# A two-layer transformer kernel: the rotation by even and odd blocks, row maxima by halves, and three transfers moved

## The diff under test

In layer 1 the columns of the q and k weights are permuted on the host, so that one block of 128 rows holds the even elements of 8 heads and the next the odd ones; the second product and its weights are gone, VectorE reads the partner's block instead, and the buffers of the rotation grow from 2 to 4. The store puts the rows back, in three transfers for one. The rows of zeros that experts' inputs are scattered into are written in 8 parts during projection 0 in place of once in the routing. Half of the expert weights are issued by GpSimd in place of SyncE. In attention, even and odd maxima have places of their own, the values lag by 2 groups, not 3, the maxima's spread over the unit changes, and the second of two mask matmuls (the first, for odd heads) covers 64 columns, not 128.

```diff
-        rest_ = [sb(f"rest{u}", [P, CH]) for u in range(2)]
+        rest_ = [sb(f"rest{u}", [P, CH]) for u in range(NR)]
...
-        NQ = 2 if L else 4
+        NQ = 4
...
-                sp.dma_start(ws[:, :, :], T.wqks_dram.rearrange("(k p) n -> p k n", p=P)).then_inc(w_in, 16)
...
+                    if L:
+                        dst = T.qk_dram[batch(c)][blk // KD][:, :, token(c):token(c) + CH]\
+                            .rearrange("s (h a d) t -> s a h d t", a=2, d=DH // 2)
+                        for i in range(3):
+                            sp.dma_start(dst[i, blk % KD], sp_[n % NSP][:, i, :]).then_inc(sp_out[n % NSP], 16)
+                        return
...
-                    dve.wait_ge(projected, n + 1)
-                    if n >= 2:
-                        dve.wait_ge(low, n - 1)
+                    dve.wait_ge(projected, n // 2 + 1)
+                    if n >= NR:
+                        dve.wait_ge(low, n - NR + 1)
+                    other = n ^ 1
...
-                    dve.scalar_tensor_tensor(t2_[n % 2][:, :], psW[n % NQ][:, :], bqk[:, 1, blk:blk + 1],
+                    dve.scalar_tensor_tensor(t2_[n % NR][:, :], psQ[other % NQ][:, :], bqk[:, blk ^ 1:(blk ^ 1) + 1],
...
+                    if L == 0:
+                        lo, end = (SLOT0 + 2) * c // NE, (SLOT0 + 2) * (c + 1) // NE
+                        pool.dma_start(T.sorted_dram[0].rearrange("(s p) d -> p s d", p=P)[:, lo:end, :],
+                                       bc(T.zero[:, :], 1, end - lo)).then_inc(T.cleared[0], 16)
...
-                    if L:
-                        for k in range(KD):
-                            m = pe.matmul(psW[n % NQ][:, :], ws[:, k, blk * P:blk * P + P], xT[c % 2][:, k, :],
-                                          start=(k == 0), stop=(k == KD - 1))
-                    m.then_inc(projected, 1)
+                    if n % 2 or L == 0:
+                        m.then_inc(projected, 1)
...
-            if L == 0:
-                @block.gpsimd
-                def _(pool):
-                    pool.dma_start(T.sorted_dram[0].rearrange("(s p) d -> p s d", p=P),
-                                   bc(T.zero[:, :], 1, SLOT0 + 2)).then_inc(T.cleared[0], 16)
...
-                load_expert_weights(T, sp, range(NE // 2, NE))
...
+            @block.gpsimd
+            def _(pool):
+                load_expert_weights(T, pool, range(NE // 2, NE))
...
-AHEAD_AT = HG * 70
-AHEAD_FROM = HG * 64
-LAG = 3
-ORDER = '* 0m 1m * 0n 1n 2m * 3m 2n 3n * V *'.split()
+AHEAD_AT = HG * 75
+AHEAD_FROM = HG * 60
+LAG = 2
+ORDER = '0m odd 0n odd 1m odd 2m 1n 2n 3m even 3n even V even'.split()
...
-                                    x = pe.matmul(bank[:, w - P:w], T.half_id[side, part, :],
-                                                  T.half_mask[side, part, :], start=False, stop=(part == 1))
+                                    x = pe.matmul(bank[:, w - P + 64 * (part ^ h % 2):w], T.half_id[side, part, :],
+                                                  T.half_mask[side, part, 64 * (part ^ h % 2):P], start=False,
+                                                  stop=(part == 1))
```

More of the change, by code:

```diff
@@ L87, in rotary_tables @@
     f = np.arange(S, dtype=np.float32)[:, None] * inv[None, :].astype(np.float32)
-    row = np.arange(P) % DH
-    lay = lambda a: a.astype(np.float32).T[row // 2]
-    return lay(np.cos(f)), lay(np.sin(f)) * np.where(row % 2, 1, -1).astype(np.float32)[:, None]
+    lay = lambda a: a.astype(np.float32).T[np.arange(P) % (DH // 2)]
+    return lay(np.cos(f)), lay(np.sin(f))
 class Core:
@@ L179, in norm_project @@
     NSP = 4 if L else 3
+    NR = 4 if L else 2
+    SPO = 48 if L else 16
     with ExitStack() as st:
@@ L222, in norm_project @@
         if L:
-            ws = sb("ws", [P, KD, 2 * D])
-            bqk = sb("bqk", [P, 2, NBLK])
+            bqk = sb("bqk", [P, NBLK])
             bv = sb("bv", [P, D])
@@ L227, in norm_project @@
             sinT = sb("sin", [P, S])
-            t2_ = [sb(f"t2{u}", [P, CH]) for u in range(2)]
+            t2_ = [sb(f"t2{u}", [P, CH]) for u in range(NR)]
             sq = [sb(f"sq{u}", [P, D]) for u in range(2)]
-            psW = [ps(f"psW{i}", CH) for i in range(NQ)]
             tab_in = sem("tab_in")
@@ L256, in _ @@
                 if L:
-                    sp.dma_start(ws[:, :, :], T.wqks_dram.rearrange("(k p) n -> p k n", p=P)).then_inc(w_in, 16)
-                    sp.dma_start(bqk[:, :, :], T.bqk_dram).then_inc(tab_in, 16)
+                    sp.dma_start(bqk[:, :], T.bqk_dram).then_inc(tab_in, 16)
                     sp.dma_start(cosT[:, :], T.cos_dram).then_inc(tab_in, 16)
@@ L293, in _ @@
                 for i in range(NSP):
-                    sp.wait_ge(sp_out[i], 16 * len(range(i, NBLK * NCK, NSP)))
+                    sp.wait_ge(sp_out[i], SPO * len(range(i, NBLK * NCK, NSP)))
                 for u in range(2):
@@ L331, in turn @@
                     tok = slice(token(c), token(c) + CH)
-                    dve.wait_ge(projected, n + 1)
-                    if n >= 2:
-                        dve.wait_ge(low, n - 1)
-                    dve.scalar_tensor_tensor(rest_[n % 2][:, :], psQ[n % NQ][:, :], bqk[:, 0, blk:blk + 1],
+                    dve.wait_ge(projected, n // 2 + 1)
+                    if n >= NR:
+                        dve.wait_ge(low, n - NR + 1)
+                    other = n ^ 1
+                    dve.scalar_tensor_tensor(rest_[n % NR][:, :], psQ[n % NQ][:, :], bqk[:, blk:blk + 1],
                                              cosT[:, tok], ALU.add, ALU.mult)
-                    dve.scalar_tensor_tensor(t2_[n % 2][:, :], psW[n % NQ][:, :], bqk[:, 1, blk:blk + 1],
+                    dve.scalar_tensor_tensor(t2_[n % NR][:, :], psQ[other % NQ][:, :], bqk[:, blk ^ 1:(blk ^ 1) + 1],
                                              sinT[:, tok], ALU.add, ALU.mult).then_inc(turned, 1)
@@ L343, in remainder @@
                     if L:
-                        dve.tensor_tensor(rest_[n % 2][:, :], rest_[n % 2][:, :], sp_[n % NSP][:, 0, :],
+                        dve.tensor_tensor(rest_[n % NR][:, :], rest_[n % NR][:, :], sp_[n % NSP][:, 0, :],
                                           ALU.subtract).then_inc(rest, 1)
                         return
-                    if n >= 2:
-                        dve.wait_ge(low, n - 1)
-                    dve.tensor_tensor(rest_[n % 2][:, :], psQ[n % NQ][:, :], sp_[n % NSP][:, 0, :],
+                    if n >= NR:
+                        dve.wait_ge(low, n - NR + 1)
+                    dve.tensor_tensor(rest_[n % NR][:, :], psQ[n % NQ][:, :], sp_[n % NSP][:, 0, :],
                                       ALU.subtract).then_inc(rest, 1)
@@ L408, in lowest @@
                     pool.wait_ge(mid, n + 1)
-                    pool.tensor_tensor(sp_[n % NSP][:, 2, :], rest_[n % 2][:, :], sp_[n % NSP][:, 1, :],
+                    pool.tensor_tensor(sp_[n % NSP][:, 2, :], rest_[n % NR][:, :], sp_[n % NSP][:, 1, :],
                                        ALU.subtract).then_inc(low, 1)
@@ L418, in _ @@
                         pool.wait_ge(turned, n + 1)
-                        pool.tensor_tensor(rest_[n % 2][:, :], rest_[n % 2][:, :], t2_[n % 2][:, :], ALU.add)\
-                            .then_inc(summed, 1)
+                        pool.tensor_tensor(rest_[n % NR][:, :], rest_[n % NR][:, :], t2_[n % NR][:, :],
+                                           ALU.add if n % 2 else ALU.subtract).then_inc(summed, 1)
                         if n:
                             lowest(n - 1)
+                    if L == 0:
+                        lo, end = (SLOT0 + 2) * c // NE, (SLOT0 + 2) * (c + 1) // NE
+                        pool.dma_start(T.sorted_dram[0].rearrange("(s p) d -> p s d", p=P)[:, lo:end, :],
+                                       bc(T.zero[:, :], 1, end - lo)).then_inc(T.cleared[0], 16)
                 if L:
@@ L435, in copy_x @@
                         if c >= 2:
-                            act.wait_ge(projected, NBLK * (c - 1))
+                            act.wait_ge(projected, NBLK * (c - 1) // (2 if L else 1))
                             act.wait_ge(vdone, 2 * (c - 1))
@@ L445, in highest @@
                     if n >= NSP:
-                        act.wait_ge(sp_out[n % NSP], 16 * (n // NSP))
-                    act.copy(sp_[n % NSP][:, 0, :], rest_[n % 2][:, :] if L else psQ[n % NQ][:, :]).then_inc(hi, 1)
+                        act.wait_ge(sp_out[n % NSP], SPO * (n // NSP))
+                    act.copy(sp_[n % NSP][:, 0, :], rest_[n % NR][:, :] if L else psQ[n % NQ][:, :]).then_inc(hi, 1)
                 def middle(c, blk):
@@ L451, in middle @@
                     act.wait_ge(rest, n + 1)
-                    act.copy(sp_[n % NSP][:, 1, :], rest_[n % 2][:, :]).then_inc(mid, 1)
+                    act.copy(sp_[n % NSP][:, 1, :], rest_[n % NR][:, :]).then_inc(mid, 1)
                 def round_x(c):
@@ L505, in project @@
```

(66 more changed lines are left out.)

## The program it belongs to

```python
def _rope(x, theta):
    ...
    x_even = x[..., ::2]
    x_odd = x[..., 1::2]
    rot = jnp.stack((x_even * cos - x_odd * sin, x_even * sin + x_odd * cos), axis=-1)
    return rot.reshape(x.shape)
...
xn = _layernorm(x, axis=-1)
s = _L0_attn_ref(xn, L0_attn_W_Q, L0_attn_W_K, L0_attn_W_V, L0_attn_W_o)
g = _silu(_L0_ffn_ref(xn, ...))
x = x + s * g
xn = _layernorm(x, axis=-1)
s = _L1_attn_ref(xn, L1_attn_Wqkv, L1_attn_bqkv, L1_attn_Wproj, L1_attn_bproj)
g = _silu(_L1_ffn_ref(xn, ...))
x = x + s * g
```

## The kernel as it stood

| what | value |
|---|---|
| time, median of 3 runs | 3045.42 us (3037.75 to 3045.87) |
| profiled execution | 3050.9 us, span 3049.2 us |
| busy, whole span | PE 85%, DVE 65%, ACT 56%, POOL 21% |
| granted PE clock, mean | 0.924 |
| 160 to 190 us (end of routing 0, start of attention 0) | PE 0 of 30 us, DMA share 0.94 |
| 400 to 600 us (attention 0) | PE 193.58, DVE 163.59, ACT 147.41 of 200 us, clock 0.98 |
| 1550 to 1600 us (projection 1) | PE 42.82, DVE 25.87, ACT 13.72, POOL 18.60 of 50 us, clock 0.91 |
| 2300 to 2500 us (attention 1) | PE 194.28, DVE 165.47, ACT 149.37 of 200 us, clock 0.99 |

### One profiled run, no edit

The page is one execution under the profiler, slowest core; times in us unless marked ns, Lnnn a source line. Parts: engine busy times, 40 slices in busy tenths (PEclk is TensorE's granted clock), DMA queues, the critical chain, the costliest instruction groups (busy, mean ns, idle before and its releaser), DMA issues. The chain is left out here.

```text
span 3049.2 us, 55381 instructions
## 1 busy us (share of the span) xinstructions
PE 2593.8 (85%) x19448; PEld 1226.7 (40%) x19449; DVE 1979.5 (65%) x3935; ACT 1700.3 (56%) x3736; POOL 649.6 (21%) x821
## 2 busy tenths in 40 slices
PE   7839999999999969999768628989999999977765
PEld 4513333333333326666534313333333333324544
DVE  6648877787788702122656358768878888816758
ACT  2305766777777743333423313667777777765652
POOL 1325101101111200000424424331111111111236
PEclk9858999999999989999989857999999999989988
DMA  5581203403312331110653342033032212012237
GB/s 181 166 169 57 43 16 43 112 10 43 50 21 31 112 130 32 33 32 31 206 184 112 110 74 49 27 55 50 9 43 50 36 23 43 2 48 81 73 107 224
DMA packets 163687, 222.11 MB, mean 73 GB/s; under 512 B 17712, under 2 KB 136368, under 8 KB 162960
## 3 DMA queue, kind: packets, MB, share of 16 engines
q1 hardware_dynamic: 140752, 170.07, 23.8%
q0 software_dynamic: 12928, 39.73, 4.0%
q10 hardware_dynamic: 9792, 9.44, 0.9%
HBM read 134.89 MB, written 83.76 MB: 72 GB/s over the span
## 5 line engine op out<-in xcount | busy, mean ns | idle before, releaser
L1934 DVE TENSOR_REDUCE s_piece<-s_psM 128x1 f32<-128x512 f32 (+3 forms) x2560 | 1385.2, 602 | 377.9 <-PE s_psM L1824 223.5
L1917 ACT ACTIVATE w<-s_psS 128x512 f32<-128x512 f32 (+3 forms) x1280 | 580.3, 540 | 217.6 <-PE s_psS L1850 215.5
L1917 ACT ACTIVATE s_pr<-s_psS 128x512 f32<-128x512 f32 (+3 forms) x1280 | 580.2, 540 | 201.0 <-PE s_psS L1850 199.3
L1850 PE MATMUL s_psS<-w 64*128 64x512 bf16 (+7 forms) x2560 | 456.2, 356 | 23.7 <-DMA w<-s_rows 22.7
L1824 PE MATMUL s_psM<-w 64*128 64x512 bf16 (+3 forms) x1280 | 394.9, 368 | 57.4 <-DMA w<-qk 43.1
L1824 PE MATMUL s_psM<-s_kX,s_qX 64*128 64x512 bf16 (+3 forms) x1280 | 390.6, 364 | 55.4 <-DMA s_kY<-qk 41.3
L1850 PE MATMUL s_psS<-s_qX,s_kX 64*128 64x512 bf16 (+3 forms) x1280 | 338.5, 353 | 12.9 <-DMA s_qY<-s_rows 11.6
L1868 PE MATMUL s_psV<-s_pr,s_va 128*32 128x512 f32 (+3 forms) x2560 | 303.5, 547 | 13.4 <-POOL s_pr L1766 12.0
L1868 PE MATMUL s_psV<-w,s_va 128*32 128x512 f32 (+3 forms) x2560 | 305.3, 550 | 3.6 <-POOL w L1766 1.9
L1850 PE MATMUL s_psS<-s_qY,s_kY 34*128 34x512 bf16 (+3 forms) x1280 | 307.3, 352 | 0.0
L1828 PE MATMUL s_psM<-half_mask,half_id 64*128 64x128 bf16 x2048 | 269.6, 225 | 0.0
(11 more groups left out here) (197 smaller groups left out, 3187.5 us busy)
## 6 DMA issues: line engine op xcount, KB each, us to landing
qk<-a_sp SPq DMA_DIRECT2D x64, 384.0 KB, 2.6
w<-qk SPq DMA_DIRECT2D x192, 128.0 KB, 10.6
e_xs<-sorted SPq DMA_DIRECT2D x79, 128.0 KB, 2.1
result<-e_y ACTq DMA_DIRECT2D x36, 256.0 KB, 2.2
v<-a_vs SPq DMA_DIRECT2D x32, 256.0 KB, 3.1
s_raw<-v SPq DMA_DIRECT2D x16, 512.0 KB, 3.4
w<-in_w POOLq DMA_DIRECT2D x8, 1024.0 KB, 13.9
w<-in_w SPq DMA_DIRECT2D x8, 1024.0 KB, 12.6
```

The lines of the kernel that those rows point to most:

```text
L1850: x = pe.matmul(psS[slot % RS][:, a:CH], kk[par][rows_, h // 2, j * P:j * P + P], qq[par][rows_, h // 2, c * CH + a:c * CH + CH], start=op ...
L1917: act.activation(pr[:, (HG * g + h) % NPB, a:CH], psS[slot % RS][:, a:CH], ACT.Exp, scale=float(DH) ** -0.5).then_inc(exped, plan.fills_s( ...
L1934: dve.tensor_reduce(piece[c % 2][:, i4, h, kc:kc + 1], psM[slot % RM][:, 0:w], AX.X, ALU.max, negate=True).then_inc(reduced, plan.fills_m( ...
```

## Expected

Each of four stretches had its own limit: the rotation-buffer loop in projection 1, waits for data in attention 0 and experts 0, TensorE's time in attention. Minus 42, 8, 6 and 25 took 3045 to 2964 us; 2905 to 3010, 8 in 10.

## On the chip

Faster: a run takes 2.6% less time than it did.

The changed kernel took 2963.68 us (median of 4 runs, 2960.22 to 2969.82), against 3042.86 us of the kernel before (median of 4): a ratio of 0.9744 with a 95% interval of 0.9721 to 0.9766. The profiled executions have spans of 3049.2 and 2962.8 us, 86.4 us apart. The table cuts them at matmuls which both kernels have, read from the timelines of TensorE.

A forecast was written before the change was run, and what follows sets the result against it.

The forecast's parts named there:

- the attention term: Both attentions, limited by TensorE's time: minus 25 us, 10 from shorter masks and 15 from the new order.
- Projection of layer 1: Projection 1, wholly on the path: four rotation buffers end VectorE's wait and TensorE loses second products, minus 42 us.
- the loop: Projection 1: two rotation buffers hold it, VectorE idling 63.8 us until GpSimd wrote the low part of two blocks earlier.
- What remains: Projection 1 after the change: VectorE's own work with some waits for GpSimd's sums of 1.63 us each, 20 us staying.
- Zeros written earlier: Start of attention 0: TensorE's 43.15 us wait for q and k shrinks, projection 0 pays a little, minus 8 us.
- Expert weights on GpSimd's queue: Experts 0: TensorE's 11.76 us wait for a 128 KB input issued behind the weights shrinks, minus 6 us.
- the half masks: Attention: 64 columns fewer in half of 2,048 masks, at most 29 us, counted as 10 us.
- the new order at 15 us: Attention: matmuls on lower and upper rows set next to each other, before only partly so, give 15 us.
- The forecast's strongest way to a slower kernel: Attention: maxima in two bursts make TensorE and VectorE wait, 96 us against 56 gained, ending at 3085 us; slower 0.04.

## Looking back

### Why the prediction was right, and which of its terms was mis-sized

The forecast was 2964 us, 81 us below the time before; 2963.7 us were measured. Two causes make most of the gain: four rotation buffers in place of two in projection 1 (33.8 us by themselves), and the new order of attention's steps (27 us). Of the forecast's four terms three came out close, 42, 8 and 6 us against 38.4, 4.7 and 5.9 us in the traces, and the attention term, minus 25 us, was too small: the traces show minus 39.5 us. That the sum fell within 1 us is luck: three terms were 7 us too large together and one 14.5 us too small, and the two profiled executions lie 7 us further apart than the medians.

**Projection of layer 1: 42 us forecast, 38.4 us measured, and the loop as forecast.** Rotation, sum and three-way split form a loop through the rotation's buffers. The timeline of the kernel before shows one turn of it (start, duration, engine, [idle before]):

```profile
1592.34 0.75 DVE L335 SCALAR_TENSOR_TENSOR a_rest<-a_psQ,a_bqk,a_cos 128x512 f32<-128x512 f32 x1 [3.64 <-POOL a_sp L409]
...
1593.01 0.74 DVE L337 SCALAR_TENSOR_TENSOR a_t<-a_psW,a_bqk,a_sin 128x512 f32<-128x512 f32 x1
...
1593.83 1.64 POOL L419 TENSOR_TENSOR a_rest<-a_rest,a_t 128x512 f32<-128x512 f32 x1 [1.59 <-DVE a_t L337]
...
1596.72 1.16 POOL L409 TENSOR_TENSOR a_sp<-a_rest,a_sp 128x512 bf16<-128x512 f32 x1 [1.25 <-ACT a_sp L452]
...
1597.98 0.75 DVE L335 SCALAR_TENSOR_TENSOR a_rest<-a_psQ,a_bqk,a_cos 128x512 f32<-128x512 f32 x1 [3.03 <-POOL a_sp L409]
```

One turn takes 5.64 us. GpSimd works for 2.80 us of it and VectorE for 2.61 us, mostly in turns, and VectorE begins the next rotation when GpSimd has left the buffer. With two buffers put back into the changed kernel, the stage and its tail took 204.2 us, hardly less than the 205.6 us of before although 63 us of matmuls were gone. With four buffers put into the kernel before and the matmuls left, it took 171.9 us. So the buffers alone gave 33.8 us, the halved products alone 1.4 us, both together 38.4 us.

What remains was forecast as VectorE's own work with some waits for GpSimd. That is so only in part: VectorE is busy for 103.29 of 143.40 us, and its waits are mainly 22.7 us for TensorE and 11.8 us for ScalarE, none for GpSimd's low part. TensorE in turn stands eight times, 33.8 us in all, for a copy of transposed x by ScalarE. The changed kernel's timeline shows one such wait:

```profile
1600.72 1.27 POOL L425 TENSOR_TENSOR a_rest<-a_rest,a_t 128x512 f32<-128x512 f32 x1
...
1602.02 0.62 ACT L457 CAST a_sp<-a_rest 128x512 bf16<-128x512 f32 x1 [2.49 <-POOL a_rest L425]
1602.54 0.61 ACT L462 CAST a_sp<-a_rest 128x512 bf16<-128x512 f32 x1
...
1603.06 1.06 ACT L450 COPY a_xT<-a_psT 128x512 f32<-128x512 f32 x2
...
1604.18 1.22 PE L519 MATMUL a_psQ<-a_xT,a_w 128*128 128x512 f32 x1 [4.88 <-ACT a_xT L450]
```

In ScalarE's program the copy stands behind parts of q and k that wait for GpSimd's sum, so GpSimd holds up TensorE through ScalarE. Placing the copy earlier was not tried.

**Zeros written earlier: 8 us forecast, 4.7 us measured.** The wait for q and k did fall by 8.1 us, from 43.15 to 35.05 us. The routing ahead of it began 3.4 us later, though (its first copy at 154.01 in place of 150.63 us), while projection 0 ended only 0.4 us later. The last of the 8 pieces of zeros was issued at 146.35 us and landed 6.3 us later, at 152.6 us, 1.4 us before that copy; in the kernel before, the last q and k landed at 149.4 us, 1.2 us before it. So the trace points to the last piece of zeros, issued too late to be hidden, as what the routing waited for. It was not tried. In the six kernels with this change attention 0 began at 193.8 to 197.1 us, in the two without it at 198.5 and 200.6 us.

**Expert weights on GpSimd's queue: 6 us forecast, 5.9 us measured**, and not by the wait alone. The 11.76 us for the third input are gone, but 3.28 us for the fourth and 2.10 us for the second have come, and the first grew from 6.35 to 9.09 us: TensorE's waits for inputs went from 18.1 to 14.5 us, 3.6 us of the 5.9. This was read from the traces and not isolated. In the six kernels with this change the stretch took 351.9 to 354.6 us, in the two without it 360.1 and 362.6 us.

**Attention: 25 us forecast, 39.5 us measured; here a term was mis-sized.** The forecast gave 10 us to the half masks and 15 us to matmuls of the lower and upper rows that now stand side by side. The masks: with full ones put back both attentions took 1773.1 us, against 1772.3 and 1765.2 us in two kernels with half ones, so 0 to 8 us in the new order, and 10 to 13 us in the old one. The step that failed in size is the new order at 15 us: with the old list, lag and spread put back, both attentions took 1799.1 us, 27 us more than the changed kernel's 1772.3. With the new list but the old lag and spread they took 1785.5 us, so 14 us belong to the list and 13 us to lag and spread (8 and 14 us by the ratios of the whole kernels). The split is rough, as kernels with the same attention differ by up to 8 us in that sum.

Of the list, one mechanism is shown, and it is the forecast's: exchanging even and odd maxima, at the same places, cost 66 us, and of 5376 starts of matmuls of 512 columns, 2467 came less than 0.2 us after the last in place of 2847. With the old list and half masks there were 2620. The old order thus had many pairs, and it took 39 us less than the exchanged one. How lag and spread gave their part stays open: the kernel without them has as many overlaps (2861) as the changed one.

The forecast's strongest way to a slower kernel, that maxima in two bursts over three banks make the engines wait for each other, did not come true. In 600 us of attention the weight loads of the maxima waited 94.9 us for VectorE, against 196.0 us before. But those of the scores waited 90.4 us for ScalarE, against 3.2 us before, so both together fell only from 199.2 to 185.3 us. Nor do these waits tell the time: in the kernel with even and odd exchanged they were least, 164.4 us, and it was the slowest of those with the new list. That fewer waits for banks made the gain is therefore not shown.

### What to carry to other kernels

When three engines hand a buffer round in turns and none is busy all the time, count the length of the turn and the number of buffers before counting anyone's work: here two more buffers gave 33.8 us, and 63 us of removed matmuls gave 1.4 us without them and 4.6 us on top of them. When matmuls use half the rows, look at which half the neighbour uses: here exchanging the halves cost 66 us, while halving the columns of 1,024 mask matmuls gave at most 13 us. TensorE's busy share does not show what a change of order did, as it was 96% from 400 to 1000 us in both kernels; nor does the wait for one PSUM bank, as the wait can move to another. Starts that overlap, counted over the stage, told the old list from the new one and the exchanged halves from the right ones, but did not set the time by themselves.

### What the runs showed of the hardware that was not expected

TensorE's busy time is no fixed amount of work. In projection 1 a matmul of 512 f32 columns took 0.59 us on average wherever the granted clock was 1.00 (2.4 GHz), and 1.08 to 1.10 us wherever it was 0.50 (1.2 GHz), in three kernels alike. What differs is how many ran at the lower level: 19 of 256 in the kernel before (stage at 0.93), 4 of 256 with four buffers (0.98), and 31 of 128 in the changed kernel (0.86). The changed kernel's stage shows where the lower level comes (start:end, length, busy time and count of PE, PEld, DVE, ACT, POOL, granted clock, DMA share, GB/s): full work, a wait, work at the lower level, full work again.

```profile
1590.00:1599.30 9.30, 9.30 (x36) 5.77 (x34) 6.87 (x17) 3.90 (x14) 4.06 (x4) 1.00 0.34 91
1599.30:1603.60 4.30, 0.00 (x1) 0.00 (x0) 3.25 (x7) 1.81 (x5) 2.75 (x3) 1.00 0.82 247
1603.70:1607.00 3.30, 2.82 (x4) 1.27 (x5) 3.30 (x6) 1.74 (x4) 2.05 (x3) 0.50 0.63 180
1607.10:1617.00 9.90, 9.90 (x38) 6.01 (x36) 7.74 (x20) 4.80 (x17) 5.00 (x4) 1.00 0.35 96
```

TensorE stood seven times in this stage for 3.9 to 4.9 us, and each time the clock fell, between 1.2 us before the end of the wait and 1.2 us after it, for 3.4 or 6.8 us. In the kernel before it fell so at four of its five waits of 3.3 to 5.0 us. With four buffers in the kernel before it never stood longer than 0.72 us from 1548 to 1694 us, and the clock stayed at 1.00. So work that is taken from an engine that then waits is partly paid back at the lower clock.

GpSimd's sum of two tiles of 128x512 f32 took one of two times. In the kernel before 31 of 32 took 1.64 to 1.66 us. In the turn shown above it began at 1593.83 us, while VectorE subtracted one SBUF tile from another (1593.67 to 1594.35 us). In the changed kernel 24 of 32 took 1.26 to 1.32 us, as here, where VectorE rotates from PSUM at that moment:

```profile
1578.70 0.75 DVE L341 SCALAR_TENSOR_TENSOR a_rest<-a_psQ,a_bqk,a_cos 128x512 f32<-128x512 f32 x1 [0.63 <-PE a_psQ L519]
1579.05 1.27 POOL L425 TENSOR_TENSOR a_rest<-a_rest,a_t 128x512 f32<-128x512 f32 x1
```

The eight kernels measured here have 256 such sums. In 125, VectorE's subtraction of two SBUF tiles was running when the sum began, and all of them took 1.64 to 1.72 us. In the other 131 it was not, and all took 1.26 to 1.32 us, also the 11 in which VectorE was just adding a tile in SBUF to one in PSUM.

The Trainium skill, "SBUF — State Buffer", in "Who interferes with whom", says that a VectorE instruction with two SBUF inputs contends with a GpSimd instruction that reads SBUF. All 256 sums here agree, at a cost of about 0.37 us each; it was not tried by itself.
